# Inverting a slot list with bf16 one-hots: token numbers split into lane and tile in two expert stages

**Trace summary.** How to read it: one execution, slowest core, us unless ns; L and a number is a source line. 1 busy time by engine, 2 the same in 40 slices (tenths; PEclk the granted TensorE clock), 3 DMA queues, 4 the chain that set the end, 5 groups by cost and what they waited for, 6 DMA issues and landing times. The chain is left out here.

```text
span 2393.6 us, 34651 instructions
## 1 busy us (share of the span) xinstructions
PE 1869.5 (78%) x9256; PEld 1235.3 (52%) x9256; DVE 1531.9 (64%) x3278; ACT 936.3 (39%) x2069; POOL 780.0 (33%) x580
## 2 busy tenths in 40 slices
PE   3999947777777758876999867887359999778883
PEld 2666623332333325544666567776235566577773
DVE  5666549888888966775666556554774454565553
ACT  2332245544454427763232112554143334204552
POOL 0000038777777742110000012776001110205773
PEclk9999958999999989996999956999678999758997
DMA  3000013333334320001000040111300000401115
GB/s 98 1 0 1 1 59 132 124 126 123 119 121 141 124 85 1 0 0 27 1 0 1 14 144 15 50 50 43 86 0 1 1 0 0 131 27 37 50 49 162
DMA packets 90004, 128.28 MB, mean 54 GB/s; under 512 B 19148, under 2 KB 63288, under 8 KB 89928
## 3 DMA queue, kind: packets, MB, share of 16 engines
q1 hardware_dynamic: 69272, 94.86, 12.4%
q0 software_dynamic: 12064, 28.23, 4.1%
q10 hardware_dynamic: 8592, 4.26, 0.6%
HBM read 104.90 MB, written 22.41 MB: 53 GB/s over the span
## 5 line engine op out<-in xcount | busy, mean ns | idle before, releaser
L777 POOL TENSOR_TENSOR scan_dec<-scan_dec,scan_c_all 128x1024 f32<-128x1024 f32 x128 | 301.1, 2357 | 107.7 <-DVE scan_dec L634 107.7
L634 DVE TENSOR_TENSOR_SCAN scan_dec<-scan_dec,ps 128x1024 f32<-128x1024 f32 x128 | 292.6, 2286 | 12.5 <-DVE ps L627 0.9
L833 PE MATMUL ps<-scan_dec,ident 128*128 128x512 f32 x512 | 247.7, 609 | 0.0
L627 DVE TENSOR_TENSOR ps<-scan_dtu,ps 128x1024 f32<-128x1024 f32 x128 | 157.4, 1230 | 49.0 <-PE ps L822 33.7
L718 ACT ACTIVATE scan_dec<-scan_dt,scan_a_neg 128x1024 f32<-128x1024 f32 x128 | 145.5, 1143 | 76.1 <-PE ps L833 58.7
L822 PE MATMUL ps<-scan_bc,scan_sel 128*128 128x512 bf16 x256 | 81.0, 399 | 116.2 <-DVE ps L627 115.0
L833 PEld LDWEIGHTS ps<-scan_dec,ident 128*128 128x128 f32 x512 | 101.5, 198 | 91.5 <-issue 74.8
L751 POOL TENSOR_TENSOR scan_rest<-scan_raw,scan_bc 128x512 f32<-128x512 f32 x16 | 18.5, 1156 | 328.4 <-ACT scan_bc L678 328.4
L1893 POOL TENSOR_TENSOR attn_tp<-attn_powers,attn_feats 128x1280 f32 x14 | 32.7, 2333 | 284.7 <-PE ps L2029 284.7
L822 PEld LDWEIGHTS ps<-scan_bc,scan_sel 128*128 128x128 bf16 x256 | 16.8, 98 | 202.3 <-DVE ps L627 194.1
L361 ACT ACTIVATE ffn_a_silu<-ps 128x512 f32<-128x512 f32 x80 | 47.8, 598 | 166.1 <-PE ps L412 166.1
(11 more groups left out here) (454 smaller groups left out, 4640.0 us busy)
## 6 DMA issues: line engine op xcount, KB each, us to landing
scan_c_all<-normalised_rows SPq DMA_DIRECT2D x128, 512.0 KB, 3.7
normalised_rows<-ffn_c_xn SPq DMA_DIRECT2D x16, 256.0 KB, 2.3
ffn_c_y_in<-expert_rows SPq DMA_DIRECT2D x16, 256.0 KB, 2.8
normalised_rows<-ffn_d_xn SPq DMA_DIRECT2D x16, 256.0 KB, 2.4
ffn_d_y_in<-expert_rows SPq DMA_DIRECT2D x16, 256.0 KB, 5.1
out_x<-X ACTq DMA_DIRECT2D x16, 256.0 KB, 5.4
ffn_c_w<-in_L_ffn_W POOLq DMA_DIRECT2D x1, 2048.0 KB, 9.7
ffn_c_w<-in_L_ffn_W POOLq DMA_DIRECT2D x8, 256.0 KB, 9.1
```

Of the source, the lines that this page charges most:

```text
L627: dve.tensor_tensor(two(2), dtu[:, u, :], two(0), ALU.mult).then_inc(inc_done, 1)
L634: dve.tensor_tensor_scan(out=dec[:, n % RS, :], data0=dec[:, n % RS, :], data1=two(2), initial=0.0, op0=ALU.mult, op1=ALU.add).then_inc(sc ...
L777: pool.tensor_tensor(dec[:, n % RS, :], dec[:, n % RS, :], c_all[:, n % CB, :], ALU.mult).then_inc(out_done, 1)
L833: last = pe.matmul(ps[:, 4 + h, :], k.ident[:], dec[:, n % RS, h * BLOCK:(h + 1) * BLOCK], start=False, stop=n == N - 1)
```

**Old kernel.**

| | before |
|---|---|
| time, median of 3 runs (lowest to highest) | 2396.28 us (2393.02 to 2398.62) |
| the profiled execution: its time, its span | 2395.36 us, 2393.6 us |
| TensorE (PE) busy | 1869.5 us, 78% of the span |
| VectorE (DVE) busy | 1531.9 us, 64% |
| ScalarE (ACT) busy | 936.3 us, 39% |
| GpSimd (POOL) busy | 780.0 us, 33% |

**Task.**

```python
def _L1_ffn_ref(x, router_w, router_b, W1, b1, W2, b2):
    xf = x.reshape(b * l, d)
    logits = xf @ router_w + router_b
    top1 = jnp.argmax(logits, axis=-1)
    h = jax.nn.gelu(jnp.einsum('td,edf->etf', xf, W1) + b1[:, None, :], approximate=False)
    y_all = jnp.einsum('etf,efd->etd', h, W2) + b2[:, None, :]
    onehot = jax.nn.one_hot(top1, E, dtype=x.dtype)
    yf = jnp.einsum('te,etd->td', onehot, y_all)
    return yf.reshape(b, l, d)
...
    x = x + 0.5 * _L0_ffn_ref(_layernorm(x, axis=-1), ...)
    x = x + _L0_attn_ref(_layernorm(x, axis=-1), ...)
    x = x + 0.5 * _L0_ffn_ref(_layernorm(x, axis=-1), ...)
    x = x + 0.5 * _L1_ffn_ref(_layernorm(x, axis=-1), ...)
    x = x + _L1_attn_ref(_layernorm(x, axis=-1), ...)
    x = x + 0.5 * _L1_ffn_ref(_layernorm(x, axis=-1), ...)
```

**Patch.** The one-hots become bf16, and with them the matmuls. Since a token number (up to 8,192) doesn't fit bf16, it is split: the tile one-hot is written twice, once times the lane of the token plus one (at most 128) and once times the number of its tile (at most 63), so the matmul's moving operand grows from 72 to 144 columns; afterwards the two sums are put together again (tile times 128 plus lane). The three broadcast operations of a group of four tiles become three operations for each tile, with one value of each partition (`tile_lo`, `tile_hi`, `tile_no`, `lane1`) as scalar operands; the multiplication is fused into the comparison. There are four buffers in place of two.

```diff
-            OG = 4
-            oh_lo, oh_hi = psb("oh_lo", [P, 2, OG, P]), psb("oh_hi", [P, 2, OG, ROWS])
+            OG, OR = 4, 4
+            oh_lo, oh_hi = psb("oh_lo", [P, OR, OG, P], BF16), psb("oh_hi", [P, OR, OG, 2 * ROWS], BF16)
+            row_bf, lane_bf, zeros_bf = psb("row_bf", [P, ROWS], BF16), psb("lane_bf", [P, P], BF16), psb("zeros_bf", [P, 2 * ROWS], BF16)
...
+                    step(dve.memset(zeros_bf[:], 0.0))
...
+                    step(dve.tensor_copy(row_bf[:], row_no[:]))
+                    step(dve.tensor_copy(lane_bf[:], lane[:]))
...
-                    dve.sem_inc(inverted, 2)
-                    per_tile = lambda a, t, n: a[:, bass.ds(t, OG)].rearrange("p (t a) -> p t a", a=1).broadcast_to([P, OG, n])
-                    same = lambda a, n: a[:].rearrange("p (a n) -> p a n", a=1).broadcast_to([P, OG, n])
-                    with dve.Fori(0, T // OG // 2) as half:
-                        for u in range(2):
-                            i = half * 2 + u
+                    dve.sem_inc(inverted, OR)
+                    lane1 = token1[:, 0:1]
+                    with dve.Fori(0, T // OG // OR) as turn:
+                        for u in range(OR):
+                            i = turn * OR + u
                             dve.wait_ge(inverted, i + 1)
-                            dve.tensor_tensor(oh_hi[:, u, :, :], same(row_no, ROWS), per_tile(hi, i * OG, ROWS), ALU.is_equal).then_inc(onehots, 1)
-                            dve.tensor_tensor(oh_lo[:, u, :, :], same(lane, P), per_tile(lo, i * OG, P), ALU.is_equal).then_inc(onehots, 1)
-                            dve.wait_ge(onehots, i * 3 + 1)
-                            dve.tensor_tensor(oh_hi[:, u, :, :], oh_hi[:, u, :, :], per_tile(token1, i * OG, ROWS), ALU.mult).then_inc(onehots, 1)
+                            for t in range(OG):
+                                tile_no, tile_hi, tile_lo = (a[:, bass.ds(i * OG + t, 1)] for a in (row_no, hi, lo))
+                                dve.tensor_scalar(oh_lo[:, u, t, :], lane_bf[:], tile_lo, None, ALU.is_equal)
+                                dve.tensor_scalar(oh_hi[:, u, t, 0:ROWS], row_bf[:], tile_hi, lane1, ALU.is_equal, ALU.mult)
+                                last = dve.tensor_scalar(oh_hi[:, u, t, ROWS:2 * ROWS], row_bf[:], tile_hi, tile_no, ALU.is_equal, ALU.mult)
+                            last.then_inc(onehots, 1)
...
-                    step(dve.tensor_copy(gather_row[:, 0:ROWS], ps[:, 5, 0:ROWS]))
+                    step(dve.tensor_copy(scatter_row[:], ps[:, 5, 0:ROWS]))
+                    step(dve.scalar_tensor_tensor(out=gather_row[:, 0:ROWS], in0=ps[:, 5, ROWS:2 * ROWS], scalar=float(P), in1=scatter_row[:],
+                                                  op0=ALU.mult, op1=ALU.add))
...
-                    pe.matmul(ps[:, 5, 0:ROWS], zeros[:, 0:P], zeros[:, 0:ROWS], start=True, stop=False)
-                    with pe.Fori(0, T // OG // 2) as half:
-                        for u in range(2):
-                            pe.wait_ge(onehots, (half * 2 + u) * 3 + 3)
+                    pe.matmul(ps[:, 5, 0:2 * ROWS], zeros_bf[:, 0:P], zeros_bf[:], start=True, stop=False)
+                    with pe.Fori(0, T // OG // OR) as turn:
+                        for u in range(OR):
+                            pe.wait_ge(onehots, turn * OR + u + 1)
                             for t in range(OG):
-                                last = pe.matmul(ps[:, 5, 0:ROWS], oh_lo[:, u, t, :], oh_hi[:, u, t, :], start=False, stop=False)
+                                last = pe.matmul(ps[:, 5, 0:2 * ROWS], oh_lo[:, u, t, :], oh_hi[:, u, t, :], start=False, stop=False)
                             last.then_inc(inverted, 1)
-                    pe.matmul(ps[:, 5, 0:ROWS], zeros[:, 0:P], zeros[:, 0:ROWS], start=False, stop=True).then_inc(inverse, 1)
+                    pe.matmul(ps[:, 5, 0:2 * ROWS], zeros_bf[:, 0:P], zeros_bf[:], start=False, stop=True).then_inc(inverse, 1)
```

**Predicted.** VectorE was to become the limit: 37 to 41.5 us for 64 tiles against 31.0, plus about 2 us of expert work and 0.7 us; 9 to 13 us a stage, about 20 us for two, giving 2416 us, range 2402 to 2430.

**Effect.** Slower: a run takes 0.69% more time than it did.

| | before | after |
|---|---|---|
| time, median | 2396.76 us (2393.02 to 2398.62, 4 runs) | 2412.45 us (2411.81 to 2414.63, 4 runs) |
| ratio, 95% interval | | 1.0069 (1.0052 to 1.0086) |
| span of the profiled execution | 2393.6 us | 2410.5 us |
| first inversion, from the first one-hot to the copy out of PSUM | 31.00 us (1438.86 to 1469.86) | 38.89 us (1438.11 to 1477.00) |
| second inversion, the same | 31.00 us (2131.10 to 2162.10) | 39.23 us (2139.18 to 2178.41) |

The changed kernel is 15.7 us slower. The line of the windows view for the first inversion answers to the earlier trace rows; the columns are the stretch, its length, the busy time (x instructions) of PE, PEld, DVE, ACT and POOL, the granted clock, and DMA.

A forecast was written before the change was run, and what follows sets the result against it.

The forecast's parts named there:

- TensorE leaves the path: Inversion: TensorE, busy 29.4 of 31.1 us, stops setting the pace with half as many passes, in bf16; VectorE becomes the limit.
- The price of a narrow operation: VectorE's one-hots: fixed 0.13 us with one scalar operand, 0.19 with two, plus elements; 0.58 to 0.65 us a tile.
- The way to the other side: Small bf16 operations start every 0.10 us or so: VectorE needs 19 us, 2378 us in all; chance of faster 0.10.
- The tail behind the loop: End of inversion: VectorE's work on the expert numbers, hidden before, comes behind its one-hots, about 2 us.
- The extra operation that puts the two sums together: After the one-hot loop: one more operation on the sums and two conversions add 0.7 us.
- The size: Each stage grows by 9 to 13 us, less if steps are shorter than in fp32; two stages by about 20 us.
- the cost of the elements: bf16 tensor_scalar in the one-hots: element cost estimated between the fp32 rate, 0.5 ns an element, and half of it.

**Why the prediction was right.**

**The main cause.** The change moved the limit of the inversion (from the first one-hot to the copy of the sum out of PSUM) from TensorE to VectorE, and left VectorE with more fixed costs, 32.6 us, than it had work before, 24.5 us. Building the one-hots took 192 operations a stage, 0.58 us from start to start for a tile's three, 37.05 us for 64 tiles; the inversion grew from 31.0 us to 38.9 in one stage and 39.2 in the other, 16.1 us together, and the median grew by 15.7 us. With broadcast operations over a group of four tiles put back, four of them, and the split, the bf16 one-hots, the matmuls and the four buffers of the change kept, the inversion took 29.15 us and the kernel 0.9988 of the time before (0.9975 to 1.0001). The narrow operations, with the two conversions that only they need, are therefore worth about 0.8% of the time: 1.0069 against 0.9988.

**TensorE leaves the path: right.** The prediction took TensorE for the limit before, and said that half the passes, in bf16, would end that. Its busy time in the first inversion fell from 29.4 to 10.7 us at the same granted clock of 0.50, the lower of its two levels (1.2 GHz), and it waited 1.66 us for VectorE ahead of each group. These 18.7 us of busy time bought nothing, since VectorE was by then the later of the two. One reading was too simple: TensorE's pace before was not all its own. In the trace before its passes start every 0.213 us, but behind every second group it stands still for about 0.2 us until VectorE's next one-hots are there, 1.4 us in a stage. With two narrow fp32 operations a tile and four buffers these pauses are gone, and the inversion took 29.95 us, about one microsecond less than before. The kernel before with four buffers and nothing else changed was not run.

**The price of a narrow operation: right, and at the low end.** The prediction read a fixed 0.13 us for an operation with one scalar operand and 0.19 us for two from fp32 operations of other stages, and bracketed the bf16 cost of the elements, for which it had no row, between the fp32 rate and half of it: 0.58 to 0.65 us a tile. Measured: 0.58. The way to the other side that it named, a start every 0.10 us, didn't come: the steps are 0.16 and 0.21 us. With the tile one-hots written twice as wide, the loop grew by only 2.43 us in 128 operations, 0.26 ns an element. So the fixed part is 0.21 - 0.02 = 0.19 us with two scalar operands and, if its elements cost the same, 0.16 - 0.03 = 0.13 us with one, and 64 x (0.13 + 0.19 + 0.19) = 32.6 of the loop's 37.05 us are fixed costs. The Trainium skill has such a cost in "VectorE: DVE Perf Modes", section "The TRN2 errata": SBUF latency is exposed between instructions, not within a tile, so that "many small tiles pay it per-tile". The traces agree that the cost is paid per operation, 0.19 of the 0.21 us of a 72-element one; what it consists of they don't show. The Trainium skill, in the tier table of "VectorE: DVE Perf Modes" (section "The perf-mode tier table"), lists bf16 `tensor_scalar` at the 4x mode and fp32 `tensor_tensor` at 1x. The rates in the traces agree with that: 0.26 ns an element here, against 1.0 ns for `tensor_tensor` with fp32 inputs, whose step was 0.60 us for 512 elements and 0.37 for 288 in the run with wide operations. The fast rate was obtained, on the small part of the cost.

**The tail behind the loop: right.** Three VectorE operations that find each row's expert were hidden behind TensorE's last group before; the prediction had them come behind the last one-hot, about 2 us. It took 1.84 us. The extra operation that puts the two sums together took 0.27 us and the two conversions to bf16 0.36 us of the path (0.59 us from the last logits to the first reduction, 0.23 before), 0.6 together, where 0.7 was forecast.

**The size: a little high.** The prediction gave 9 to 13 us a stage and about 20 us in all. The traces give 7.9 and 8.2 us up to the copy, and with the 0.6 us about 8.5 and 8.9 a stage, so 17.4 us; the medians differ by 15.7. The term that was too large is the cost of the elements, whose upper bound, the fp32 rate, was given as much weight as the lower one, which held: with 37 us for the loop the prediction's own sum is 37 + 2 + 0.7 - 31.0 = 8.7 us a stage. The 1.7 us between that sum of the traces, 17.4, and the medians' 15.7 are not accounted for.

**What is ruled out.** Working out the addresses of the scalar operands isn't it: with the loop unrolled and all addresses constant it took 37.09 us. The split isn't it in itself: with wide operations the kernel has it and isn't slower than before. And narrow operations don't have to lengthen the kernel: with two fp32 operations a tile in place of the group's three wide ones, and four buffers, it took 1.0010 of the time before (0.9998 to 1.0022). They are dearer for VectorE even then, 1.70 us a group against 1.35, but TensorE needs 1.71 us a group in fp32 and covers it. With two buffers the same edit lengthened the inversion to 33.86 us and the kernel to 1.0025 (1.0010 to 1.0040). It is the third operation for each tile, which the split requires, at 0.21 us, 13.4 us a stage, that puts VectorE (37.05 us) above the 31.0 us of the whole inversion before; without it the two others would need 64 x 0.37 = 23.7 us. That last figure is worked out from the steps; no run was made without the third operation.

**What stays open.** With narrow fp32 operations and four buffers the two inversions are 2 us shorter by the trace, and the whole time doesn't show it. In the two traces the stretch between the inversions took as much more, 663.5 us against 661.2. Its code is nearly the same in all seven traces (the changed kernel has 0.6 us more in it), and it took between 657.3 and 665.8 us; what makes it vary is open. So a single time of this kernel can't show a change of a few microseconds, where the trace of the stage can.

**What to carry to other kernels.**

Before a bottleneck is relieved, price the engine that comes next: here VectorE was busy for 24.5 of the stretch's 31.1 us, so with VectorE's work as it was no saving on TensorE could be worth more than the other 6.6, and every operation added to VectorE counted against them. Price small operations by the step from start to start, found from two lengths of the same form; here bf16 made the elements cheaper and left the fixed part as it was in fp32, and at 72 elements the elements are a tenth of the cost. When two engines hand buffers to each other at nearly the same pace (here 1.70 and 1.71 us a group), two buffers can be too few: the inversion with two narrow fp32 operations a tile took 33.9 us with two and 30.0 with four.

**What the runs showed of the hardware that was not expected.**

A `tensor_tensor` whose tile inputs are bf16 and whose other input is a broadcast fp32 value was no faster than one in fp32: 0.37 us for 288 elements either way, a price that the forecast for the wide operations already used. A second scalar operand, with the second operation that uses it, adds 0.06 us to the fixed cost of a `tensor_scalar`, as much as 230 of its bf16 elements; the runs don't part the operand from the operation. And TensorE, fed without a break at a granted clock of 0.50, started an fp32 pass of 72 columns every 0.213 us (127 steps from 1441.0 to 1468.1 us), where the kernel before had 0.225 on average (1440.3 to 1468.9), so part of what looked like its own pace was waiting.
